# Closing stretch of a graph-attention kernel: residual add, closing normalisations and the moments of two context tiles change engines

## The diff under test

The residual of the second graph's four tiles is one VectorE operation each, max with 0 and add; ScalarE's ReLU and GpSimd's add of tiles 0 to 2 are gone. ScalarE normalises tiles 0, 1 and 2 at the close, VectorE only tile 3. For context tiles 2 and 3 ScalarE takes the sum and the sum of squared deviations in two passes over the tile with a small operation between, and VectorE no longer takes these tiles' first moments. The addition of eps to the closing variance moves from GpSimd to VectorE. GpSimd makes the deviation of context tile 0 ahead of the first graph's second inverse deviation, and VectorE takes the closing moments of each tile one tile earlier.

```diff
@@ -57,8 +57,9 @@
 ALL_TILES = (tuple(range(NT)),)
 PIECES = (ALL_TILES, ALL_TILES, ((0, 1), (2, 3)), ((0,), (1,), (2,), (3,)))
 
-RELU_ACT = (tuple(range(NT)), (0, 1, 2))
-ACT_CLOSING = (tuple(range(NT)), (0, 1))
+RELU_ACT = (tuple(range(NT)), ())
+ACT_CLOSING = (tuple(range(NT)), (0, 1, 2))
+ACT_STATS = (2, 3)
 
 
 def wait(eng, sem, value):
@@ -120,6 +121,7 @@
     stats2, mv2 = [sb(f"stats2_{u}", [P, NT, 6]) for u in range(NB)], [sb(f"mv2_{u}", [P, NT, 2]) for u in range(NB)]
     var2, rstd2 = [sb(f"var2_{u}", [P, NT]) for u in range(NB)], [sb(f"rstd2_{u}", [P, NT]) for u in range(NB)]
     shift2 = [sb(f"shift2_{u}", [P, NT]) for u in range(NB)]
+    c_sum, c_mean_neg, c_square = (sb(name, [P, NT]) for name in ("c_sum", "c_mean_neg", "c_square"))
     bv_row, oT = sb("bv_row", [P, D]), sb("oT", [P, N])
     y = [sb(f"y{u}", [P, NT, D]) for u in range(NB)]
     stage1 = sb("stage1", [P, DC, D])
@@ -216,8 +218,11 @@
     std_ready, den_ready, f_ready, z_ready = sem("std_ready"), sem("den_ready"), sem("f_ready"), sem("z_ready")
     pick_ready, b_hi, b_lo = sem("pick_ready"), sem("b_hi"), sem("b_lo")
 
+    c_summed, c_mean, c_squared = sem("c_summed"), sem("c_mean"), sem("c_squared")
+
     relu_done, res_pool = sem("relu_done"), sem("res_pool")
     res_done, r_stats, r_mv, r_var, r_rstd = sem("res_done"), sem("r_stats"), sem("r_mv"), sem("r_var"), sem("r_rstd")
+    r_var_last = sem("r_var_last")
     r_shift, out_act, out_dve, out_stored = sem("r_shift"), sem("out_act"), sem("out_dve"), sem("out_stored")
 
     STACK_DMAS = 3 * HG * 16
@@ -846,6 +851,18 @@
             act.wait_ge(z_ready, scaled_upto(NB + u, n))
             nc.scalar.activation(z[:, n, :], z[:, n, :], ACT.Relu).then_inc(relu_done, 1)
 
+        def context_moments(n):
+
+            src = context_bank(SLOTS - 1, n)
+            done = ACT_STATS.index(n) + 1
+            act.wait_ge(c_done, (SLOTS - 1) * NT + n + 1)
+            nc.scalar.activation(h_f[n % 2][:, 0:D], src[:, 0:D], ACT.Identity, accum_out=c_sum[:, n:n + 1]).then_inc(c_summed, 1)
+            act.wait_ge(c_summed, done)
+            nc.scalar.activation(c_mean_neg[:, n:n + 1], c_sum[:, n:n + 1], ACT.Copy, scale=-1.0 / D).then_inc(c_mean, 1)
+            act.wait_ge(c_mean, done)
+            nc.scalar.activation(h_f[n % 2][:, 0:D], src[:, 0:D], ACT.Square, bias=c_mean_neg[:, n:n + 1],
+                                 accum_out=c_square[:, n:n + 1]).then_inc(c_squared, 1)
+
         def layernorm(u, i, n):
             act.wait_ge(r_shift, closings_upto(u, i))
             nc.scalar.activation(y[u][:, n, :], y[u][:, n, :], ACT.Identity, bias=shift2[u][:, n:n + 1],
@@ -950,11 +967,11 @@
         for i, tiles in enumerate(closing_pieces(0)):
             for n in tiles:
                 layernorm(0, i, n)
-        for n in range(NT):
-            if n in RELU_ACT[1]:
-                relu(1, n)
-            if n - 2 in ACT_CLOSING[1]:
-                layernorm(1, n - 2, n - 2)
+        context_moments(2)
+        layernorm(1, 0, 0)
+        context_moments(3)
+        for n in ACT_CLOSING[1][1:]:
+            layernorm(1, n, n)
 
     @block.vector
     def _(dve):
@@ -1146,6 +1163,12 @@
 
             src = context_bank(k, n)
             dve.wait_ge(c_done, k * NT + n + 1)
+            if k == SLOTS - 1 and n in ACT_STATS:
+                dve.wait_ge(c_squared, ACT_STATS.index(n) + 1)
+                denominator(k, n)
+                nc.vector.scalar_tensor_tensor(z[:, n, :], src[:, 0:D], c_mean_neg[:, n:n + 1], a_row[:, :], ALU.add,
+                                               ALU.mult).then_inc(c_read, 1)
+                return
             nc.vector.bn_stats(stats1[:, n, :], src[:, 0:D]).then_inc(c_stats, 1)
             denominator(k, n)
             mean_var(k, n)
@@ -1160,7 +1183,9 @@
             tiles = PIECES[k][i]
             cols = slice(tiles[0], tiles[-1] + 1)
             dve.wait_ge(std_ready, pieces_upto(k, i))
-            nc.vector.scalar_tensor_tensor(dens[:, cols], std[:, cols], STD_SAMPLE, den[:, cols], ALU.mult,
+            by_act = k == SLOTS - 1 and tiles[0] in ACT_STATS
+            nc.vector.scalar_tensor_tensor(dens[:, cols], std[:, cols], (D - 1.0) ** -0.5 if by_act else STD_SAMPLE,
+                                           den[:, cols], ALU.mult,
                                            ALU.add).then_inc(den_ready, 1)
             dve.wait_ge(den_ready, pieces_upto(k, i))
             nc.vector.reciprocal(fac[:, cols], dens[:, cols]).then_inc(f_ready, 1)
@@ -1186,11 +1211,14 @@
                 if n in RELU_ACT[u]:
                     dve.wait_ge(res_pool, relus_upto(u, n))
                 else:
-                    dve.wait_ge(res_done, 1)
+                    dve.wait_ge(res_done, n + 1)
                 nc.vector.bn_stats(stats2[u][:, n, :], y[u][:, n, :]).then_inc(r_stats, 1)
             for n in closing_pieces(u)[i]:
                 dve.wait_ge(r_stats, u * NT + n + 1)
                 nc.vector.bn_aggr(mv2[u][:, n, :], stats2[u][:, n, :]).then_inc(r_mv, 1)
+                if u:
+                    dve.wait_ge(r_mv, u * NT + n + 1)
+                    nc.vector.tensor_scalar(var2[u][:, n:n + 1], mv2[u][:, n, 1:2], EPS, None, ALU.add).then_inc(r_var_last, 1)
 
         def layernorm(u, i):
             for n in closing_pieces(u)[i]:
@@ -1328,14 +1356,12 @@
         closing_moments(0, 1)
         for n in range(NT):
             context_centered(k, n)
-            if n > 1:
-                closing_moments(1, n - 2)
+            if n:
+                closing_moments(1, n - 1)
             scale_context(k, n)
-        residual(1, NT - 1)
-        for n in range(NT - 2, NT):
-            closing_moments(1, n)
-        for n in range(NT - 2, NT):
-            layernorm(1, n)
+            residual(1, n)
+        closing_moments(1, NT - 1)
+        layernorm(1, NT - 1)
 
     @block.gpsimd
     def _(pool):
@@ -1397,8 +1423,12 @@
 
             tiles = PIECES[k][i]
             cols = slice(tiles[0], tiles[-1] + 1)
+            wait(pool, f_ready, pieces_upto(k, -1))
+            if k == SLOTS - 1 and tiles[0] in ACT_STATS:
+                pool.wait_ge(c_squared, ACT_STATS.index(tiles[0]) + 1)
+                nc.gpsimd.tensor_tensor(std[:, cols], c_square[:, cols], half[:, cols], ALU.pow).then_inc(std_ready, 1)
+                return
             pool.wait_ge(c_mv, k * NT + tiles[-1] + 1)
-            wait(pool, f_ready, pieces_upto(k, -1))
             nc.gpsimd.tensor_tensor(std[:, cols], mv1[:, cols, 1], half[:, cols], ALU.pow).then_inc(std_ready, 1)
 
         def row_lo(k, t):
@@ -1414,9 +1444,12 @@
 
             tiles, done = closing_pieces(u)[i], closings_upto(u, i)
             cols = slice(tiles[0], tiles[-1] + 1)
-            pool.wait_ge(r_mv, u * NT + tiles[-1] + 1)
-            nc.gpsimd.tensor_scalar(var2[u][:, cols], mv2[u][:, cols, 1], EPS, None, ALU.add).then_inc(r_var, 1)
-            pool.wait_ge(r_var, done)
+            if u == 0:
+                pool.wait_ge(r_mv, tiles[-1] + 1)
+                nc.gpsimd.tensor_scalar(var2[u][:, cols], mv2[u][:, cols, 1], EPS, None, ALU.add).then_inc(r_var, 1)
+                pool.wait_ge(r_var, done)
+            else:
+                pool.wait_ge(r_var_last, tiles[-1] + 1)
             nc.gpsimd.tensor_tensor(rstd2[u][:, cols], var2[u][:, cols], half_neg[:, cols], ALU.pow).then_inc(r_rstd, 1)
             if tiles[0] not in ACT_CLOSING[u]:
                 return
@@ -1476,16 +1509,13 @@
             if k == 0:
                 layer_weight_lo(3)
                 layer_weight_lo(4)
-        for i in range(len(closing_pieces(0))):
-            inverse_std(0, i)
+        inverse_std(0, 0)
         deviation(SLOTS - 1, 0)
+        inverse_std(0, 1)
         for n in range(1, NT):
             deviation(SLOTS - 1, n)
-            add_relu(1, n - 1)
-            if n > 1:
-                inverse_std(1, n - 2)
-        for n in range(NT - 2, NT):
-            inverse_std(1, n)
+            inverse_std(1, n - 1)
+        inverse_std(1, NT - 1)
 
 
 def kernel(x, adj, L0_gnn_Wq, L0_gnn_bq, L0_gnn_Wk, L0_gnn_bk, L0_gnn_Wv, L0_gnn_bv, L0_gnn_beta,
```

## The program it belongs to

```python
def _layer_norm(z, a, b, eps=0.001):
    mu = jnp.mean(z, axis=-1, keepdims=True)
    sigma = jnp.std(z, axis=-1, keepdims=True, ddof=1)
    return (z - mu) / (sigma + eps) * a + b
...
    delta_exp_u = jnp.exp(u) * adj
    attention = delta_exp_u / (jnp.sum(delta_exp_u, axis=2, keepdims=True) + 1e-10)
    h_lin = jnp.einsum('bsh,oh->bso', h, W_lin[l]) + b_lin[l]
    ctx = jnp.matmul(attention, h_lin)
    h = jax.nn.relu(_layer_norm(ctx, ln_a[l], ln_b[l]))
...
x = _layernorm(x + _L1_gnn_ref(...), axis=-1)   # (x - m) / sqrt(v + 1e-5)
```

## The kernel as it stood

| what | before |
|---|---|
| time, median of 3 | 337.16 us |
| time of the profiled execution | 337.15 us |
| its span, slowest core (core 2) | 335.4 us |
| PE busy, share of the span | 90% |
| DVE busy | 73% |
| ACT busy | 56% |
| POOL busy | 38% |
| chain that ended last: PE, DVE, ACT | 61%, 17%, 7% |

### Profiler output for the unedited kernel

How to read it: one execution, slowest core, us unless ns; L and a number is a source line. 1 busy time by engine, 2 the same in 40 slices (tenths; PEclk the granted TensorE clock), 3 DMA queues, 4 the chain that set the end, 5 groups by cost and what they waited for, 6 DMA issues and landing times.

```text
span 335.4 us, 5649 instructions; the slowest of 8 cores (333.2 to 335.4 us)
## 1 busy us (share of the span) xinstructions
PE 300.9 (90%) x1940; PEld 252.0 (75%) x1940; DVE 243.6 (73%) x575; ACT 188.7 (56%) x392; POOL 126.8 (38%) x132
## 2 busy tenths in 40 slices
PE   1769999999999888999999999999899999999940
PEld 0558867887778546678689879998699987989840
DVE  2699677978978787777639953588555784599696
ACT  3578987979878867787641543137311363033531
POOL 2027447960001810053041368634251051554555
PEclk9979999999999959999999999999999999999995
DMA  6664775694433277000029200200000000000022
GB/s 141 188 136 117 160 186 130 162 285 110 105 78 86 54 151 246 0 4 1 2 83 189 98 2 0 70 2 1 0 2 0 2 1 0 2 0 1 2 94 94
DMA packets 18140, 25.02 MB, mean 75 GB/s; under 512 B 3392, under 2 KB 11072, under 8 KB 18112
## 3 DMA queue, kind: packets, MB, share of 16 engines
q1 hardware_dynamic: 18112, 24.66, 28.9%
HBM read 14.95 MB, written 1.57 MB: 49 GB/s over the span
## 4 chain that ended last, share of the span: by engine, by line
PE 61%; DVE 17%; ACT 7%; issue 6%; DMA 4%; POOL 2%; SPq 2%; POOLq 0%; DVEq 0%; ACTq 0%
PE bank L475 12%; PE bank L627 11%; PE bank L696 7%; PE bank L491 7%; PE bank L442 6%; PE bank L652 6%; PE bank L468 5%; PE bank L678 4%; PE bank L449 3%; DVE e_row L1110 3%; DMA x_raw<-in_xT 2%; ACT e_row L834 2%; DMA y<-in_Wv 2%; DVE sm L1004 2%; SPq L388 1%
## 5 line engine op out<-in xcount | busy, mean ns | idle before, releaser
L789 ACT ACTIVATE sm<-sm,least 128x512 f32<-128x512 f32 x96 | 69.5, 724 | 13.6 <-DVE least L1004 12.6
L1004 DVE CUSTOM_DVE_ANT_0 sm<-bank,bias 128x512 f32<-128x512 f32 x96 | 65.2, 684 | 11.2 <-PE bank L468 10.3
L475 PE MATMUL bank<-ident,sm 128*128 128x128 f32 x384 | 59.3, 278 | 4.3 <-DVE pT L1013 4.0
L475 PEld LDWEIGHTS bank<-ident,sm 128*128 128x128 f32 x384 | 46.3, 142 | 20.6 <-issue 8.5
L468 PE MATMUL bank<-k_stack,q_stack 96*128 96x512 f32 x96 | 42.4, 442 | 4.8 <-DMA q_stack<-q_hi_part 4.8
L1013 DVE COPY pT<-bank 128x512 f32<-128x512 f32 x48 | 33.0, 687 | 13.8 <-PE bank L475 13.8
L442 PE MATMUL bank<-xs,weights 128*128 128x512 f32 x108 | 35.5, 449 | 7.4 <-ACT xs L766 7.4
L797 ACT COPY pT<-bank 128x512 f32<-128x512 f32 x48 | 27.7, 578 | 14.0 <-PE bank L475 13.7
L627 PE MATMUL bank<-xs,weights 128*128 128x512 f32 x108 | 29.9, 409 | 1.9 <-DVE m_left L1081 1.4
L1406 POOL TENSOR_TENSOR e_part<-e_row,e_part 128x512 fp32r<-128x512 f32 x12 | 17.0, 1417 | 37.6 <-ACT e_part L839 37.6
L1370 POOL TENSOR_TENSOR weights<-x_raw,weights 128x1152 fp32r<-128x1152 f32 x3 | 8.0, 2682 | 58.3 <-ACT weights L807 58.3
(11 more groups left out here) (143 smaller groups left out, 587.6 us busy)
## 6 DMA issues: line engine op xcount, KB each, us to landing
q_stack<-q_hi_part SPq DMA_DIRECT2D x48, 64.0 KB, 2.0
k_stack<-k_hi_part SPq DMA_DIRECT2D x40, 64.0 KB, 2.1
aT<-in_adjT SPq DMA_DIRECT2D x2, 1024.0 KB, 7.7
x_raw<-in_xT SPq DMA_DIRECT2D x6, 256.0 KB, 4.8
y<-in_x SPq DMA_DIRECT2D x2, 768.0 KB, 8.4
q_stack<-q_lo_part SPq DMA_DIRECT2D x20, 64.0 KB, 2.4
bias<-in_adj SPq DMA_DIRECT2D x2, 512.0 KB, 7.8
bias<-in_adj SPq DMA_DIRECT2D x1, 1024.0 KB, 10.0
```

Source lines behind the costliest of these rows:

```text
L475: last = nc.tensor.transpose(ps_t[T % 2][:, m * P:(m + 1) * P], sm[:, T % RING, m * P:(m + 1) * P], ident[:, :])
L789: nc.scalar.activation(tile, tile, ACT.Exp, bias=least[:, T % RING:T % RING + 1], scale=-1.0, accum_out=sums[G % 2][:, n, j:j + 1]).then_i ...
L1004: nc.vector.tensor_tensor_reduce(out=sm[:, T % RING, :], in0=ps_s[T % 3][:, :], in1=bias[u][:, t // HG, :], scale=1.0, scalar=BIG, op0=ALU ...
```

## On the chip

Change in run time: -0.49%.

The changed kernel took 335.27 us (median of 6 executions, 334.59 to 335.96) against 337.26 us before (median of 6). The ratio is 0.9951 with a 95% interval of 0.993 to 0.9972: 0.3 to 0.7% faster. Applied to 337.26 us, the ratio is a gain of 1.65 us, with 0.9 to 2.4 us as its bounds.

A forecast was written before the change was run, and what follows sets the result against it. From tile 0's deviation on, one chain through nearly gapless VectorE sets the end, so its work and waits count: -1.3 - 1.2 - 1.3 + 1.7 + 0.5 - 0.1 = -1.7 us. Predicted 335.5 us, range 334.4 to 336.9 us.

The forecast's parts named there:

- wait for tile 0's deviation: Last slot's tile 0: VectorE's 1.34 us idle for the deviation goes away, because GpSimd makes it earlier; -1.3 us.
- small operations held by GpSimd's adds: VectorE's four 128x1 operations, held until GpSimd's residual adds end, took 1.8 us; without the adds some 1.2 us are saved.
- three residuals: VectorE's closing line: three residuals of 0.56 us each are added, +1.7 us.
- first moments of tiles 2 and 3: VectorE loses these moments, 0.55 us each and about 0.1 for the aggregation; -1.3 us.
- three additions of eps: VectorE's closing line: three additions of eps on the way, about 0.16 us each, +0.5 us.
- closing moments and normalisations: Close: tile 2's moments move ahead of tile 3's scaling, one normalisation with its wait goes to ScalarE; about cancels, -0.1 us.
- the last wait of 0.46 us: Close: VectorE's 0.46 us of waiting goes to ScalarE with one normalisation of 0.48 us.
- ScalarE's pass: Context tiles 2 and 3: some 1.7 us with waits, ending before VectorE asks by about 0.4 and 1 us.
- The way to a slower kernel that the forecast named: ScalarE's pass of about 3.5 us: tile 3's squares come 2.3 us late, kernel 337.8 us; no separate chance given.

## Review

### Why the prediction was right

The forecast was 335.5 us, 1.7 us less than before, by a sum over VectorE's line in the closing stretch. The measured median is 335.27 us, and the ratio to before gives 335.6 us. The stretch itself, from the start of the last slot's first moments of tile 0 to the end of the last normalisation, shrank by 2.00 us, from 16.92 to 14.92 us. So the mechanism and the direction were right and the sum was 0.3 us too small; that 335.5 and 335.6 lie so close is partly luck, as the ratio's interval alone spans 0.9 to 2.4 us of gain.

The main cause: in the closing stretch the end of the kernel hangs on one line of VectorE operations, and the change takes more from that line than it adds. It takes away two of VectorE's four first moments (with these alone put back the stretch grew by 1.51 us), the wait for the first deviation (1.22 us, likewise), and the time for which GpSimd's residual adds held small VectorE operations (1.2 us). It adds three residuals to the line; together with the end of the holding they cost 0.49 us when made alone in the kernel before.

Each part, in microseconds. The third column is read from distances between VectorE starts, after less before. The last gives what a run that isolates the part says of it: a part put back in the changed kernel (its cost with the sign turned round), or made alone in the kernel before:

| part of VectorE's line | forecast | both traces | a run that isolates it |
|---|---|---|---|
| wait for tile 0's deviation | -1.3 | -1.24 | -1.22 |
| small operations held by GpSimd's adds | -1.2 | -1.22 | +0.49 with the next row |
| three residuals | +1.7 | +1.78 | |
| first moments of tiles 2 and 3 | -1.3 | -1.49 | -1.51 |
| three additions of eps | +0.5 | +0.55 | none |
| closing moments and normalisations | -0.1 | -0.37 | none |
| sum | -1.7 | -1.99 | |

- The wait for GpSimd's deviation of tile 0: in the changed kernel with only GpSimd's order put back (the first graph's second inverse deviation ahead of this deviation), VectorE idled 1.32 us again and the stretch was 1.22 us longer. Right, and about 0.1 too large.
- The holding of a small VectorE operation by a GpSimd add, against three more residuals on VectorE: with this part alone in the kernel before, the stretch grew by 0.49 us against a forecast of 0.5. The four small operations (`dens`, 128x1) fell from 1.8 to 0.6 us in the changed kernel. That it is the add that holds them was shown by adding one: under an extra 2.11 us add on GpSimd that nobody waited for, the 128x1 operation with two tensor operands took 1.36 us instead of 0.15 and ended 0.01 us after the add. The Trainium skill, SBUF — State Buffer, "Who interferes with whom", says that a VectorE instruction with two SBUF inputs contends with a GpSimd instruction that reads SBUF, and that one with at most one such input, outside the two-port modes, doesn't. The traces agree on both: aggregation and eps, with one tensor each, ran in 0.18 and 0.15 us under the same add.
- The first moments of tiles 2 and 3: 0.75 us a tile where 0.65 was allowed. In the run with the moments back on VectorE, a tile's line ran 0.81 us from their start to the start of the centring (323.79 to 324.60); in the changed kernel, 0.07 us from the denominator's start (322.34 to 322.41). The difference of 0.74 us is what starts show and durations don't: the aggregation alone put 0.22 us in front of the centring, and 0.1 was allowed for it.
- Three additions of eps: no run isolates them. In the trace of the changed kernel 0.28 us lie between the aggregation's start and the next `dens` with an eps operation between them (320.55 to 320.83), where it was 0.10 us before (324.95 to 325.05), so about 0.18 us each.
- The closing: this is the term that was mis-sized most, by 0.27 us, and no run isolates it. From the last residual's start to the end it took 2.70 us after (327.82 to 330.52) and 3.65 us before (329.44 to 333.09), 0.95 us less. Against that, a tile's closing moments now stand ahead of tile 1's `dens`: from the start of the centring to `dens` it is 1.40 us after (319.43 to 320.83) and 0.64 before (320.65 to 321.29), 0.76 more, of which 0.18 is the eps counted above. That leaves -0.95 + 0.58 = -0.37 us. The forecast also let the last wait of 0.46 us go to ScalarE. It was that of tile 3, which stays: VectorE idled 0.32 and 0.46 us ahead of its two closing normalisations before, and 0.67 us ahead of the one that is left.
- ScalarE's pass, forecast at 1.7 us and done 0.4 us (tile 2) and 1 us (tile 3) before it is wanted: it took 1.50 us, and the slack was 0.53 us and, for tile 3, 1.2 us (done at 324.11, wanted at 325.32). The way to a slower kernel that the forecast named, a pass of 3.5 us, did not come about.

The kernel's whole time can't judge such terms, because the stretch's start alone moves by more than a microsecond from core to core and from profile to profile.

### What to carry to other kernels

Where one engine's line sets the end, add up that line in the trace from a fixed start to a fixed end, price each operation by the distance to the next one's start (the aggregation was 0.18 us long and cost 0.22), and judge by that stretch; the whole time was too coarse for single parts of 0.5 us. Do this for before and after side by side: here it leaves 0.01 of 2.00 us open, and it shows which term of a forecast was off. Look at what a helper engine does in the same microseconds: 1 us adds on GpSimd held up VectorE operations that didn't need their result, and moving three of them onto VectorE cost 0.5 us instead of 1.7. Look at the order of a helper's steps too: with two GpSimd steps swapped back, 1.2 of the 2.0 us were lost.

### What the runs showed of the hardware

- A VectorE operation held by a GpSimd add keeps its place in the records: it starts as usual and is long. A 128x1 one ended 0.01 to 0.02 us after the add. A 128x384 one ended 0.42 us after it, where it takes 0.62 alone, so about 0.2 us of it had passed during the hold. The Trainium skill, SBUF — State Buffer, "SBUF: two separate sides", says that whichever of the two starts first has the pair of ports that they share for its whole instruction, and that the other fully blocks. The measured 0.42 us agrees with the waiting and adds that the front of the blocked instruction isn't paid again.
- Two short adds in a row held VectorE for less than one long add: a 128x1 operation that started within 0.1 us of the gap between them took 0.15 us, at both places where this was tried. That it slipped into the gap is an inference; the long add shows that a 128x1 operation is held otherwise.
- It goes the other way too: where GpSimd's 128x1 power started 0.06 us into VectorE's two-tensor residual (324.90 against 324.84), it took 0.91 us and ended 0.41 us after the residual. Where VectorE's two-tensor scaling started 0.22 us after such a power (324.19 against 323.97), the power took its usual 0.55 us and the scaling its usual 0.62. In the changed kernel the longer power cost nothing, as it had 1 us of slack.
- ScalarE's sum over a 128x384 tile from PSUM shows as two records, 0.47 us for the operation and 0.19 us for reading the accumulator, 0.56 us from the first's start to the second's end.
